# The last stage of a decoder layer with rows and weights turned by DMA, fp16 scores, and the gate summed on VectorE

**Profile.** One profiled execution on the slowest core, in us unless ns is written; L12 is line 12 of the kernel. 1 busy time (PEld: TensorE's weight loads), 2 busy tenths in 40 slices (PEclk: granted clock), 3 DMA queues, 4 the chain that ended last, 5 costly groups with the idle time before them and its releaser, 6 DMA issues.

```text
span 1284.6 us, 19534 instructions
## 1 busy us (share of the span) xinstructions
PE 1052.6 (82%) x6836; PEld 637.3 (50%) x6864; DVE 908.9 (71%) x1696; ACT 502.2 (39%) x657; POOL 121.0 (9%) x79
## 2 busy tenths in 40 slices
PE   1055999998688860799999779884899999999997
PEld 0053555554443330455555334332777777786774
DVE  4496778779889968686787988986554655646644
ACT  0306664655632201756556562210233233233321
POOL 0171000000000000000000000000603023112200
PEclk9986999999899985899999989997799999999999
DMA  9940000025015760000003313547212113111102
GB/s 323 305 203 1 1 1 1 1 74 189 2 67 201 265 229 27 1 1 2 1 1 134 129 37 130 199 182 297 83 49 115 79 70 131 65 65 65 65 33 99
DMA packets 48041, 126.06 MB, mean 98 GB/s; under 512 B 8208, under 2 KB 8208, under 8 KB 41556
## 3 DMA queue, kind: packets, MB, share of 16 engines
q1 hardware_dynamic: 28560, 73.93, 15.6%
q0 software_dynamic: 4384, 33.04, 6.6%
q10 hardware_dynamic: 15012, 18.01, 4.1%
HBM read 85.38 MB, written 39.59 MB: 97 GB/s over the span
## 4 chain that ended last, share of the span: by engine, by line
PE 54%; DVE 22%; issue 10%; ACT 7%; ACTq 4%; DMA 2%; DVEq 1%; SPq 0%
PE bank L791 15%; PE bank L686 11%; PE bank L700 11%; PE bank L733 9%; DVE arena L1006 3%; ACTq L443 2%; DVE arena L1073 2%; PE bank L671 2%; PE bank L782 2%; DVE arena L1278 2%; ACT arena L509 1%; DVE arena L1121 1%; PE bank L799 1%; PE bank L827 1%; DMA x_spill<-arena 1%
## 5 line engine op out<-in xcount | busy, mean ns | idle before, releaser
L733 PE MATMUL bank<-arena 128*128 128x512 bf16 x996 | 226.8, 383 | 11.6 <-DVE arena L1121 9.7
L791 PE MATMUL bank<-arena 128*128 128x256 f16 (+1 forms) x1920 | 225.6, 275 | 1.1 <-ACT arena L588 0.4
L791 PEld LDWEIGHTS bank<-arena 128*128 128x128 f16 (+1 forms) x1920 | 191.8, 101 | 31.5 <-issue 9.3
L686 PE MATMUL bank<-arena 128*128 128x512 f16 (+3 forms) x1152 | 198.9, 327 | 7.3 <-DVE arena L1040 6.2
L700 PE MATMUL bank<-arena 128*128 128x512 f16 x864 | 197.0, 379 | 8.2 <-DVE arena L1059 8.2
L733 PEld LDWEIGHTS bank<-arena 128*128 128x128 bf16 x1024 | 99.0, 99 | 132.7 <-DVE arena L1121 15.0
L686 PEld LDWEIGHTS bank<-arena 128*128 128x128 f16 x1152 | 104.1, 98 | 99.1 <-DVE arena L1040 9.1
L700 PEld LDWEIGHTS bank<-arena 128*128 128x128 f16 x864 | 82.8, 98 | 105.5 <-DVE arena L1059 12.5
L1006 DVE BATCH_NORM_STATS2 arena<-arena 128x6 f32<-128x512 f32 x192 | 127.1, 690 | 8.7 <-issue 3.9
L509 ACT ACTIVATE arena<-arena 128x2048 f32<-128x2048 f32 x32 | 66.5, 2090 | 100.2 <-DVE arena L1006 62.6
L575 ACT ACTIVATE arena<-bank 128x512 f16<-128x512 f32 x64 | 38.1, 596 | 155.3 <-PE bank L782 97.4
(11 more groups left out here) (192 smaller groups left out, 1297.3 us busy)
## 6 DMA issues: line engine op xcount, KB each, us to landing
arena<-in_ctx_dram SPq DMA_DIRECT2D x32, 1024.0 KB, 5.0
arena<-x_spill POOLq DMA_DIRECT2D x16, 1024.0 KB, 6.9
out_dram<-arena SPq DMA_DIRECT2D x16, 1024.0 KB, 3.9
arena<-in_x_dram SPq DMA_DIRECT2D x6, 2048.0 KB, 18.8
x_spill<-arena ACTq DMA_DIRECT2D x6, 2048.0 KB, 7.3
arena<-in_L_ffn_Wu_dram SPq DMA_DIRECT2D x4, 1024.0 KB, 10.1
arena<-in_x_dram SPq DMA_DIRECT2D x4, 1024.0 KB, 11.9
wu_split<-arena POOLq DMA_DIRECT2D x4, 1024.0 KB, 10.2
```

The lines of the kernel that those rows point to most:

```text
L686: last = nc.tensor.matmul(SB[k % 2][:, 0:n], KT[:, lk, c, s * P:(s + 1) * P], QT[:, lq, c, a:a + n], start=c == 0 and i == 0, stop=c == DC ...
L733: last = nc.tensor.matmul(SB[t % 2], q1T[:, t, k, :], Q2[:, s % 2, k, :], start=k == 0, stop=k == KC - 1)
L791: last = nc.tensor.matmul(bank[0:m, 0:TG * P], w, hT[:, q, lh, k, :], start=k == 0 and i == 0, stop=k == KC - 1 and i == 2)
```

**Starting point.**

| what | before |
|---|---|
| median of three runs | 1290.63 us |
| the profiled execution, its own time | 1286.22 us |
| its span | 1284.6 us |
| PE busy | 1052.6 us (82%) |
| DVE busy | 908.9 us (71%) |
| ACT busy | 502.2 us (39%) |
| POOL busy | 121.0 us (9%) |
| mean granted TensorE clock | 0.945 |

**Computes.**

```python
def _uncertainty(h, Wu1, bu1, Wu2, bu2):
    log_var = jnp.log1p(jnp.var(h, axis=-1))
    norm_var = log_var / (jnp.mean(log_var) + 1e-06)
    learned = (gelu(h @ Wu1.T + bu1) @ Wu2.T + bu2)[..., 0]      # Wu1: 512 x 2048
    return jnp.clip(norm_var * 0.5 + sigmoid(learned) * 2.5, 0.0, 5.0)

query = h @ Wq.T                                                 # h = layernorm(x); Wq: 64 x 2048
router_scores = einsum(query @ Wr.T, aux_keys @ Wr.T) / sqrt(48) + log_rel     # 512 slots
top_scores, top_idx = top_k(router_scores, 8)
attn = einsum(query, aux_keys[top_idx]) / sqrt(64) + log_rel[top_idx]
aux_out = (softmax(attn) @ aux_values[top_idx]) @ Wvd.T @ Wvu.T
u_norm = clip((_uncertainty(h, ...) - 0.5) / 1.5, 0.0, 1.0)
gate = sigmoid(gate_w1 * u_norm + gate_bias); gate = where(gate < 0.05, 0.0, gate)
x = x + h + gate * aux_out
```

**Change tried.** The high and low halves are made row-wise by ScalarE and VectorE, whole tiles at a time, and turned by DMA from SBUF to SBUF. ScalarE normalises a tile in place in `Y`, and later rewrites it as x + h. The softmax weights are split and turned in the same way. The two halves of `Wq` are set beside each other as one 128-column weight, with keys doubled over the partitions to match. The slot scores are three fp16 products, and `log_rel` is added outside TensorE. The learned part keeps rows on partitions: three 512-column fp16 products for each chunk, scaled on ScalarE, `bu1` added on GpSimd, gelu on ScalarE, and the sum with `wu2` on VectorE. The device loop over groups becomes straight code.

```diff
@@ SyncE: stores move to GpSimd, transposes come in
-            def store(n, q):
...
+            def turn_rows(n, t, l):
+                i = TG * n + t
+                sp.wait_ge(hlo_ready if l else hhi_ready, i + 1)
+                if n >= 2:
+                    sp.wait_ge(u_ready, TG * (n - 1))
+                sp.dma_start_transpose(hT[:, n % 2, l, :, t * P:(t + 1) * P], hrow[:, t, l, :])\
+                  .then_inc(h_turned[n % 2], 16)
+            def turn_weights(n, t):
+                sp.wait_ge(w_ready, TG * n + t + 1)
+                if n:
+                    sp.wait_ge(low_mm, n)
+                for l in range(2):
+                    sp.dma_start_transpose(wT[:, l, :, t * P:(t + 1) * P], W16[:, t, l, :]).then_inc(w_turned[t], 16)
...
@@ GpSimd
-                    pool.tensor_tensor(F[:, q, t, :], Y[:, q, t, :], hs[:, t, :], ALU.add).then_inc(y_ready, 1)
+                pool.tensor_tensor(att[:, t, :], att[:, t, :], lrb, ALU.add).then_inc(attb_ready, 1)
...
+                pool.tensor_tensor(ue[:, t, :], ue[:, t, :], bu1b, ALU.add).then_inc(ub_ready, 1)
...
@@ ScalarE
+            def normal_rows(i):
...
+                nc.scalar.activation(y, y, ACT.Identity, bias=tab[:, 4, i:i + 1], scale=tab[:, 1, i:i + 1])\
+                    .then_inc(h32_ready, 1)
+            def rows_high(i):
...
+                nc.scalar.activation(hrow[:, i % TG, 0, :], Y[:, i % NY, :], ACT.Copy).then_inc(hhi_ready, 1)
+            def rows_back(i):
...
+                nc.scalar.activation(y, y, ACT.Identity, bias=tab[:, 0, i:i + 1], scale=tab[:, 3, i:i + 1])\
+                    .then_inc(y_ready, 1)
...
+            for n in range(NG + 1):
+                if n:
+                    learned_over(n - 1, 1)
+                if n + 1 < NG:
+                    rows_high(TG * (n + 1))
+                if n < NG:
+                    query_high(n)
+                if n:
+                    gelu(n - 1, 1)
+                    low_high(n - 1)
+                if n + 1 < NG:
+                    rows_high(TG * (n + 1) + 1)
+                if n < NG:
+                    attention_over(n, 0)
+                if n:
+                    gate(n - 1)
+                if n < NG:
+                    expo(n, 0)
+                    attention_over(n, 1)
+                    expo(n, 1)
+                    learned_over(n, 0)
+                    gelu(n, 0)
+                if n + 1 < NG:
+                    for t in range(TG):
+                        rows_back(TG * (n + 1) + t)
+                if n + 2 < NG:
+                    for t in range(TG):
+                        normal_rows(TG * (n + 2) + t)
@@ TensorE
-            def turn_h(n, g, settled=False):
...
-            def turn_weights(n):
...
+            def query(n):
...
+                        last = nc.tensor.matmul(banks[2][:, 0:TG * P], WQ[:, k, :], hT[:, n % 2, l, k, :],
+                                                start=k == 0 and l == 0, stop=k == KC - 1 and l == 1)
...
+            def slot_scores(n, t):
...
+                    for j, (lq, lk) in enumerate(((0, 0), (1, 0), (0, 1))):
+                        last = nc.tensor.matmul(banks[5 + r], q16[:, lq, t * P:(t + 1) * P], SK[:, r, lk, :],
+                                                start=j == 0, stop=j == 2)
...
+            def learned(n, t, a, z):
...
+                    for j, (lh, lw) in enumerate(((0, 0), (0, 1), (1, 0))):
+                        last = nc.tensor.matmul(banks[3 + t], hT[:, n % 2, lh, k, t * P:(t + 1) * P],
+                                                WT[:, k // 4, lw, k % 4, :], start=k == 0 and j == 0,
+                                                stop=k == KC - 1 and j == 2)
...
+            for n in range(NG + 1):
+                if n < NG:
+                    query(n)
+                    learned(n, 0, 0, 4)
+                    slot_scores(n, 0)
+                if n:
...
+                    low_values(n - 1)
+                if n < NG:
+                    learned(n, 0, 4, 10)
+                    slot_scores(n, 1)
+                    learned(n, 0, 10, KC)
+                for i in range(8):
+                    if n < NG:
+                        learned(n, 1, 2 * i, 2 * i + 2)
+                    if n:
+                        finish(n - 1, i)
@@ VectorE
+            def rows_low(i):
...
+                tt(hrow[:, i % TG, 1, :], Y[:, i % NY, :], hrow[:, i % TG, 0, :], ALU.subtract).then_inc(hlo_ready, 1)
+            def learned_sum(n, t):
...
+                stt(ue[:, t, :], ue[:, t, :], 1.0, wu2b, ALU.mult, ALU.mult, accum_out=lc[:, t:t + 1])\
+                    .then_inc(lc_ready, 1)
...
+            for n in range(NG + 1):
+                if n < NG:
+                    query_low(n)
+                if n + 1 < NG:
+                    rows_low(TG * (n + 1))
+                if n:
+                    learned_sum(n - 1, 1)
+                    low_low(n - 1)
+                if n < NG:
+                    choose(n, 0)
+                if n:
+                    gate_in(n - 1)
+                if n + 1 < NG:
+                    rows_low(TG * (n + 1) + 1)
+                if n:
+                    gate_out(n - 1)
+                if n < NG:
+                    weigh(n, 0)
+                if n:
+                    finish(n - 1, 0)
+                    finish(n - 1, 1)
+                if n < NG:
+                    choose(n, 1)
+                if n:
+                    finish(n - 1, 2)
+                    finish(n - 1, 3)
+                if n < NG:
+                    learned_sum(n, 0)
+                if n:
+                    finish(n - 1, 4)
+                if n < NG:
+                    weigh(n, 1)
+                if n:
+                    for i in range(5, 8):
+                        finish(n - 1, i)
```

More of the change, by code:

```diff
@@ L67 @@
 W_CONST = W_VB + D
-W_END = W_CONST + 1900
-DVE_BATCH, DVE_PAIR = 255, 34
+W_END = W_CONST + 2000
+DVE_BATCH = 259
+NY = 8
 class Order:
@@ L324, in _ @@
                           .then_inc(ctx_loaded[j % 2], 16)
-            def store(n, q):
[L327 to L336, removed]
+            def turn_rows(n, t, l):
[11 more added lines that the diff above has]
+                    sp.dma_start_transpose(wT[:, l, :, t * P:(t + 1) * P], W16[:, t, l, :]).then_inc(w_turned[t], 16)
+            sp.wait_ge(mm_ready, 32 * B)
+            for t in range(TG):
+                for l in range(2):
+                    turn_rows(0, t, l)
+            for n in range(NG):
+                if n + 1 < NG:
+                    turn_rows(n + 1, 0, 0)
+                    turn_rows(n + 1, 0, 1)
+                    turn_rows(n + 1, 1, 0)
+                turn_weights(n, 0)
+                if n + 1 < NG:
+                    turn_rows(n + 1, 1, 1)
+                turn_weights(n, 1)
         @block.gpsimd
@@ L380, in _ @@
             hard = otmp[:, 0, :]
+            pool.wait_ge(keys_stored, 16)
             for h in range(H):
@@ L415, in _ @@
-            load(1, 1)
+            for i in range(2 * TG):
+                load(i)
+            pool.wait_ge(x2_stored[-1], 16 * B + 1)
+            for i in range(2 * TG, NY):
+                load(i)
+            pool.wait_ge(x2_counted, 32 * B + 1)
+            for dst, a in ((lrb, log_rel), (bu1b, bu1), (wu2b, wu2)):
+                pool.dma_start(dst, a.rearrange("a n -> (a n)").partition_broadcast(P) if a is wu2
+                               else a.partition_broadcast(P)).then_inc(w3_loaded, 16)
@@ L416, in _ @@
             pool.wait_ge(abs_done, 2)
-            pool.partition_all_reduce(gm3[:, 3:4], mx3[:, 3:4], P, bass.bass_isa.ReduceOp.max)\
+            pool.partition_all_reduce(gm3[:, 5:6], mx3[:, 5:6], P, bass.bass_isa.ReduceOp.max)\
                 .then_inc(absmax_all, 1)
[L420 to L426, removed]
@@ L432, in _ @@
+            for q in range(NY):
+                pool.wait_ge(stored[q], 16 * (B * NT // NY))
         @block.scalar
@@ L456, in _ @@
             act.wait_ge(scales_ready, 1)
+            for r in range(2):
+                nc.scalar.activation(keys16[:, r, 0, :], keyp[:, r, :], ACT.Copy, scale=scl3[:, 3 + r:4 + r])\
+                    .then_inc(key_hi, 1)
             for blk in range(6):
@@ new lines, in learned_over, with gelu, query_high @@
+            def learned_over(n, t):
+                i = TG * n + t
+                act.wait_ge(u_ready, i + 1)
+                if n:
+                    act.wait_ge(lc_ready, i - 1)
+                nc.scalar.activation(ue[:, t, :], banks[3 + t], ACT.Copy, scale=uns3[:, 0:1]).then_inc(ue_ready, 1)
+            def gelu(n, t):
+                act.wait_ge(ub_ready, TG * n + t + 1)
+                nc.scalar.activation(ue[:, t, :], ue[:, t, :], ACT.Gelu_apprx_tanh).then_inc(gelu_ready, 1)
+            def query_high(n):
+                act.wait_ge(q_ready, n + 1)
+                if n:
+                    act.wait_ge(sc_ready, TG * n)
```

(218 more changed lines are left out.)

397 lines of the change are left out of this document (178 added, 219 removed).

**Forecast.** TensorE bounds the old last stage; after the change a 38.5 us ScalarE-VectorE loop outlasts TensorE's 33.4. Start 915, groups 33, 231 and 30, tail near 21: span 1230, with the run's own 2 us 1232 us, between 1198 and 1278.

**After the run.** Run time went down by 5.6%.

The changed kernel takes 1217.41 us (median of four runs, 1215.83 to 1219.62) against 1289.43 us before (median of four as well, 1287.84 to 1291.49): a ratio of 0.9442, 95% interval 0.942 to 0.9464. The profiled execution took 1216.89 us, with a span of 1215.1 us against 1284.6. Executions that stand over 1.5% above the fastest of their kernel, at a lower granted clock, are left out of the comparisons by time; only the kernel with the query's high half moved ahead had any, two of its four, at 1222.85 and 1226.25 us (granted clock 0.924 and 0.927).

What follows compares the result with a forecast made beforehand.

Steps and rivals of the forecast that it cites:

- the groups: Last stage: a short first group of 33 us, six of 38.5 (231), a last one of 30.
- the start: Start of the last stage: stays near 910 us, say 915, through loads and broadcasts on one queue and first transposes.
- the tail: End of the kernel, after the last group: near the 21 us of before.
- The step that forecast 33.4 us of TensorE's work: Steady group, last stage: query 3.6, value map 1.3, learned product 20.7, scores 2.6, output 5.2; together 33.4 us.
- The loop through ScalarE and VectorE: Last stage's groups: ScalarE's order links it with VectorE; loop estimated at 38.5 us, so a group gains 7.3 us.
- the six wide passes: ScalarE, each group: six passes over 128x2048, 2.09 us each, 12.5 us on top of what it had.
- The way to the other side: Last stage: DMA transposes at 10 us per large one, group over 50 us, kernel 1325; slower overall had 0.13.

**Why the prediction was right in its direction and range, and where its steps missed.**

The prediction gave 1232 us with a range of 1198 to 1278; measured were 1217.41. It was nearer than its terms: for the groups it had 33, 231 and 30 us (the first, the six steady ones, the last) where 28.4, 210.9 and 33.3 were measured, 21 us too many in all, and the start and the tail, forecast 6.5 us too low together, took part of that back by luck.

**The main cause: TensorE's list for a group of two row tiles is shorter.** It made up nearly all of the old period and makes up all but 1.7 us of the new one. TensorE's busy time fell from 44.68 to 33.46 us and the period from 45.81 to 35.14. By the durations of the chains of before and after, the 11.2 us are about: the turning of rows 3.5 (32 transposes, 0.44 for four), of the softmax weights 1.0, the sums with `wu2` and their columns 2.6, the query 1.8, the learned product 0.7, the slot scores in fp16 1.1, the value map 0.4. Two interventions, one on each kernel, show that TensorE's time counts. In the kernel before, 3.6 us less of TensorE's work in a group made the period 3.1 us shorter and the kernel 17.0 us faster. In the changed kernel, 3.9 us more, put between the slot scores, made it 3.9 us longer and the kernel 25.1 us slower in one execution. The step that forecast 33.4 us of TensorE's work was right to 0.1 us.

**The loop through ScalarE and VectorE: there, but mis-sized.** The prediction held the groups at 38.5 us, by wide ScalarE passes strung between VectorE's choices. It named the loop's parts but didn't add them up. Measured: 35.14. Five of the six wide passes stand in the loop as it said, and 13.6 us of ScalarE and GpSimd, 4.9 of VectorE's second choice and 0.9 of the query's halves are three of its parts. The fourth is the 15.8 us from there to the second choice. TensorE's list up to the second output product, which the forecast didn't name in its loop, and VectorE's own work run there side by side and end within about 0.02 us of each other. That a loop and not the whole of TensorE's list closes the group was shown twice. With the query's 16 matmuls put back the period stayed at 35.13 us and the kernel took 3.2 us more, not 14. With the query's high half made ahead of one 1.9 us pass, and no work changed, the period fell to 33.33 us and the kernel took 1204.0 and 1206.1 us. There TensorE is busy for the whole period. So the loop costs 1.8 us over TensorE's list, and not the 5.1 that were forecast. Over the groups, 272.6 us stand where the prediction's terms give 294.

**The start: right in direction, short by 3.5 us.** The forecast was a first query at 915 us, held up by the loads on one queue and the first turnings; it came at 918.54, 11.4 us later than before counted from the end of the stage before. No load is waited for in that chain. The four first turnings run while the DMA engines are full with row tiles (DMA share 1.06): two of them took 5.4 and 11.9 us to issue, where the median of that line is 1.97. With the loads of tiles 4 to 7 held back until those turnings had landed, the first query came at 908.86 us and the kernel took 1209.59 us, 7.8 less. Counted from the end of the stage before, the way to the first query was 28.5 us then, and 36.4 to 39.4 in the changed kernel and three variants of it that left the start alone.

**The tail: 24.0 us for the forecast 21.** After TensorE's last woven product it waits 3.7 us for the second tile's weights, which SyncE turns after VectorE has split them. The value map then takes 2.73 us, where it took 1.31 in a steady group at the full 2.4 GHz: about twice as long. It ran at a granted clock of 0.50, the lower level of 1.2 GHz.

**The way to the other side, slow turnings of 10 us each: it did not happen.** A row turning took 4.3 us to land and 1.97 to issue. The room for it is limited, though: with each row turning done twice, the DMA engines were full and the groups averaged 40.15 us. The changed kernel leaves a share of 0.27 to 0.39 of them free in a steady group.

**Not foreseen: perhaps 2.8 us from the very start of the kernel.** The change takes the loads of `bu1` and `wu2`, laid out by single columns, off ScalarE's queue, where they had taken 2.90 and 6.53 us to issue. The row scales of the first batch were ready at 88.6 us for 95.5; at the end of the product stage the profiled executions are 2.8 us apart. That point moves by itself (875.8 to 880.4 us in six runs with those loads gone, 882.4 and 884.3 in two with them), and no run tried this alone, so the share of the loads isn't shown.

**What to carry to other kernels.**

When the bound engine's list gets shorter, look for the loop that closes behind it: write down who waits for whom once around a period. Here the place of one 1.9 us pass in ScalarE's order was worth 12 us over the stage. Work on the busiest engine costs its time where the loop passes: 16 matmuls weighed nothing in a steady group beside the loop, where they just filled TensorE's 1.7 us of idle time, and 18 counted in full inside it. Look also for an engine that is level with the one in the chain, as VectorE is here: a shorter list on one of the two may then give nothing. Turning by DMA cost the steady groups no wait at a DMA share of 0.61 to 0.73, and did once it was doubled. At the start of a stage, where the loads run, it cost time as well: order the first turnings ahead of the loads that nobody needs yet.

**What the runs showed of the hardware.**

A turning by DMA from SBUF to SBUF costs more of the DMA engines than its bytes tell. The DMA queues of the changed kernel from 880 us to its end (335 us):

```profile
q1 hardware_dynamic: 83968, 20.98, 34.8%
q0 software_dynamic: 4840, 34.28, 26.6%
```

The queue of the turnings moved 20.98 MB in 34.8% of the engines' time, 180 GB/s. The queue of plain loads and stores moved 34.28 MB in 26.6%, 385 GB/s. So a turned byte took 2.1 times as long as a plain one, in packets of 250 bytes on average for 7,083. Whether the small packets or the turning itself costs this isn't separated.

The Trainium skill (Advanced Engine Details and Errata, X-Bar Transpose (TRN2)) calls such transposes as fast as regular DMAs, at an expected 350 to 400 GB/s. The trace here doesn't agree: 180 GB/s by the row above, and with the row turnings doubled the engines' share was 1.01 to 1.06 while they moved 201 to 247 GB/s in all.

The issue of a row turning took SyncE's queue 1.97 us in the median, and up to 11.9 us with the DMA engines full, so SyncE stood still for that time. A wide ScalarE pass with a scale and a bias for each row and an f32 result took 2.08 us, a plain copy to fp16 1.90; which of these differences makes the 0.18 us isn't shown.
